# A Mamba-style scan with a mixture-of-experts block on one core: sigmoid by tanh, shorter softplus, and elementwise work moved from GpSimd

### What does this kernel compute?

```python
xn = (x - mean(x)) / sqrt(var(x) + 1e-5)               # x: 2 x 2048 tokens, 128 wide
out = x + scan_part(xn) + moe_part(xn)

# scan_part
dt = soft_clamp(softplus(x @ Wdt.T + bdt), 0.001, 0.1, 0.5)   # soft_clamp: a tanh, scaled and shifted
B, C = x @ WB.T, x @ WC.T                              # 16 wide
A = -exp(soft_clamp(A_log, -5, 5, 0.5))
h = exp(soft_clamp(dt * A, -8, 8, 0.5)) * h + dt * B * x      # step by step, 128 x 16 states
h = h * min(20 / (norm(h) + 1e-8), 1)
y = einsum('bdn,bn->bd', h, C) + Dp * x

# moe_part: 64 experts of width 64, 8 groups, 4 groups kept, 8 experts kept
scores = sigmoid(x @ router_w.T)
sfc = scores + correction_bias
tidx = top_k(sfc where the group is among the best 4 by the sum of its two largest, 8)
tw = scores[tidx]; tw = 2.5 * tw / (sum(tw) + 1e-20)
routed = sum over e of combine[:, e] * (relu(x @ up_w[e]) ** 2 @ down_w[e])
shared = relu(x @ shared_up_w) ** 2 @ shared_down_w
```

### What was edited?

The sigmoid of the router becomes tanh: `th = tanh(logit / 2)`, then VectorE makes `sfc` = th/2 + bias + 1/2 and `sig2` = th + 1, twice the score; the reciprocals and the 1 + exp copy are gone. The inverse root of the score starts from `sig2` and its correction step is two GpSimd products and one VectorE operation. The softplus is ln(1 + exp(min(z, 20))) in a Relu, an Exp and an Ln of ScalarE, with no absolute value, no positive part and no sum on GpSimd. `xn` is made by ScalarE with scale and shift per token, for which GpSimd computes `shift`; before, GpSimd made it (VectorE in the first chunk). The logits and B, C are copied out of PSUM by one operation. `rest` = Dp*x + DN is one VectorE operation that reads PSUM; before, ScalarE copied DN, GpSimd had multiplied Dp*x and added the copy twice. `xt` has two buffers now and `rest` one.

```diff
@@ -440,26 +444,19 @@
                     chain.wait(True)
-                    g.tensor_tensor(rstd[:, :], vare[:, :], halves[:, :], ALU.pow).then_inc(rstd_ready, 1)
-                if slot == 1 and pc:
-                    pool.wait_ge(rstd_ready, pc + 1)
-                    wait(pool, lgt_done, pc)
-                    alone(pool)
-                    for k in range(KB):
-                        i = g.tensor_scalar(xn[:, k, :], xs[:, k, :], mv[:, k, 0:1], rstd[:, k:k + 1],
-                                            ALU.subtract, ALU.mult)
-                    i.then_inc(xn_ready, 1)
+                    chain.then(g.tensor_scalar(shift[:, :], mv[:, :, 0], -1.0, None, ALU.mult))
+                    chain.then(g.tensor_tensor(rstd[:, :], vare[:, :], halves[:, :], ALU.pow))
+                    chain.wait(True)
+                    g.tensor_tensor(shift[:, :], shift[:, :], rstd[:, :], ALU.mult).then_inc(rstd_ready, 1)
                 if slot == 5:
...
                     pool.wait_ge(xhi_ready, pc + 1)
+                    if pc > 1:
+                        pool.wait_ge(rest_done, pc - 1)
                     alone(pool)
-                    chain.then(g.tensor_tensor(xt[:, :], x_hi[:, par(pc)].bitcast(F32),
+                    chain.then(g.tensor_tensor(xt[:, par(pc)], x_hi[:, par(pc)].bitcast(F32),
                                                x_lo[:, par(pc)].bitcast(F32), ALU.add))
-                if slot == 17:
-                    pool.wait_ge(zpos_ready, pc + 1)
-                    pool.wait_ge(log_done, pc + 1)
-                    g.tensor_tensor(poly[:, :], poly[:, :], zpos[:, :], ALU.add).then_inc(sp_ready, 1)
                 if slot == 18:
...
@@ -468,46 +465,33 @@
                 if slot == 19:
-                    pool.wait_ge(rootq_ready, 2 * pc + 1)
-                    pool.wait_ge(sig_one, pc + 1)
-                    g.tensor_tensor(rootq[:, :, :], rootq[:, :, :], sig1[:, :, :], ALU.mult).then_inc(roots_done, 1)
-                if slot == 21:
-                    pool.wait_ge(rootq_ready, 2 * pc + 2)
-                    g.tensor_tensor(root[:, :, :], root[:, :, :], rootq[:, :, :], ALU.mult).then_inc(roots_done, 1)
+                    pool.wait_ge(inv_ready, pc + 1)
+                    pool.wait_ge(sig_ready, pc + 1)
+                    chain.then(g.tensor_tensor(root[:, :, :], inv[:, :, :], sig2[:, :, :], ALU.mult))
+                    chain.wait(True)
+                    g.tensor_tensor(root2[:, :, :], root[:, :, :], inv[:, :, :], ALU.mult).then_inc(root_begun, 1)
                 if slot == 22:
                     pool.wait_ge(picked_ready, pc + 1)
-                    pool.wait_ge(roots_done, 2 * pc + 2)
+                    pool.wait_ge(root_ready, pc + 1)
                     wait(pool, ct_done, pc)
                     alone(pool)
-                    g.tensor_tensor(masked[:, :, :], picked[:, :, :], sig[:, :, :], ALU.mult).then_inc(psig_ready, 1)
+                    g.tensor_tensor(masked[:, :, :], picked[:, :, :], sig2[:, :, :], ALU.mult).then_inc(psig_ready, 1)
                     chain.then(g.tensor_tensor(cc[:, :, :].rearrange("p k (h s) -> p k s h", h=2),
...
                     alone(pool)
-                    chain.then(g.tensor_scalar(wsum[:, :], wsum[:, :], 1e-20, 1 / 2.5, ALU.add, ALU.mult))
+                    chain.then(g.tensor_scalar(wsum[:, :], wsum[:, :], 2e-20, 4 / 2.5, ALU.add, ALU.mult))
                     chain.wait(True)
...
                                     ALU.mult).then_inc(cc_ready, 1)
-                if slot == 12:
-                    pool.wait_ge(sig_ready, pc + 1)
-                    alone(pool)
-                    g.tensor_tensor(sfc[:, :, :], sig[:, :, :], cbias[:, :].unsqueeze(1).broadcast_to([P, KB, E]),
-                                    ALU.add).then_inc(sfc_ready, 1)
                 if slot == 25:
...
                     alone(pool)
-                    g.tensor_tensor(dtx_all[:, sl(pc)], dt_all[:, sl(pc)], xt[:, :], ALU.mult).then_inc(dtx_ready, 1)
-                if slot == 28:
-                    if not isinstance(pc, int) or pc > 1:
-                        pool.wait_ge(rest_kept, 16 * (pc - 1))
-                        alone(pool)
-
-                    g.tensor_tensor(rest[:, par(pc)], xt[:, :], dp[:, 0:1].broadcast_to([P, CT]),
-                                    ALU.mult).then_inc(rest_begun, 1)
+                    g.tensor_tensor(dtx_all[:, sl(pc)], dt_all[:, sl(pc)], xt[:, par(pc)], ALU.mult).then_inc(dtx_ready, 1)
...
@@ -515,22 +499,14 @@
-            def out_begin(c):
+            def out_sum(c):
                 wait(pool, yacc_done, (c + 1) * (N - 1))
-                pool.wait_ge(rest_begun, c + 1)
+                pool.wait_ge(rest_done, c + 1)
                 wait(pool, ot_done, c)
                 alone(pool)
-                g.tensor_tensor(ot[:, :], rest[:, par(c)], yacc[:, c % 2, :], ALU.add).then_inc(ot_begun, 1)
-
-            def out_end(c, last=False):
-                pool.wait_ge(dn_copied, c + 1)
-                pool.wait_ge(ot_begun, c + 1)
-                alone(pool)
-                if not last:
-                    g.tensor_tensor(ot[:, :], ot[:, :], zt[:, :], ALU.add).then_inc(ot_ready, 1)
-
-                g.tensor_tensor(rest[:, par(c)], rest[:, par(c)], zt[:, :], ALU.add).then_inc(rest_done, 1)
+                g.tensor_tensor(ot[:, :], rest[:, :], yacc[:, c % 2, :], ALU.add).then_inc(ot_ready, 1)
+
...
@@ -570,8 +544,9 @@
             for slot in range(SLOTS):
-                if slot == 12:
+                if slot == 1:
                     pool.wait_ge(w_late, 5 * 16)
+                    g.tensor_scalar(cbiash[:, :], cbias[:, :], 0.5, None, ALU.add).then_inc(bias_ready, 1)
                 prep(0, slot)
...
@@ -608,36 +582,29 @@
             def prep(pc, slot):
+                if slot == 2:
+                    act_e.wait_ge(rstd_ready, pc + 1)
+                    for k in range(KB):
+                        i = a.activation(xn[:, k, :], xs[:, k, :], ACT.Identity, scale=rstd[:, k:k + 1], bias=shift[:, k:k + 1])
+                    i.then_inc(xn_ready, 1)
                 if slot == 4:
...
                     act_e.wait_ge(lg_done, pc + 1)
-                    a.activation(logit[0:E, :], M[0:E, :], ACT.Copy).then_inc(lg_copied, 1)
                     wait(act_e, bc_stored, 32 * pc)
-                    a.activation(bc_all[E:E + 2 * N, :], M[E:E + 2 * N, :], ACT.Copy).then_inc(bc_ready, 1)
+                    a.activation(bc_all[:, :], M[0:E + 2 * N, :], ACT.Copy).then_inc(bc_ready, 1)
                 if slot == 9:
                     act_e.wait_ge(lgt_done, pc + 1)
-                    a.activation(sig[:, :, :].rearrange("p k e -> p (k e)"), M[:, 0:KB * E], ACT.Exp,
-                                 scale=-1.0).then_inc(sig_exp, 1)
-                    act_e.wait_ge(sig_exp, pc + 1)
-                    alone(act_e)
-                    a.activation(sig1[:, :, :], sig[:, :, :], ACT.Copy, bias=1.0).then_inc(sig_one, 1)
+                    a.activation(th[:, :, :].rearrange("p k e -> p (k e)"), M[:, 0:KB * E], ACT.Tanh,
+                                 scale=0.5).then_inc(sig_tanh, 1)
                 if slot == 11:
                     act_e.wait_ge(z_done, pc + 1)
-                    wait(act_e, sp_ready, pc)
-                    if pc > 1:
-                        act_e.wait_ge(rest_done, pc - 1)
-                    a.activation(zt[:, :], M[:, :], ACT.Identity, bias=bdt[:, 0:1]).then_inc(z_copied, 1)
-                if slot == 12:
+                    a.activation(zt[:, :], M[:, :], ACT.Relu, scale=-1.0, bias=zbias[:, 0:1]).then_inc(z_copied, 1)
+                if slot == 13:
                     act_e.wait_ge(z_copied, pc + 1)
-                    a.activation(wexp[:, :], zt[:, :], ACT.Abs).then_inc(act_prep, 1)
-                if slot == 13:
-                    act_e.wait_ge(act_prep, 2 * pc + 1)
-                    a.activation(wexp[:, :], wexp[:, :], ACT.Exp, scale=-1.0).then_inc(act_prep, 1)
-                if slot == 15:
-                    a.activation(zpos[:, :], zt[:, :], ACT.Relu).then_inc(zpos_ready, 1)
+                    a.activation(wexp[:, :], zt[:, :], ACT.Exp, scale=-1.0, bias=Z_TOP).then_inc(act_prep, 1)
                 if slot == 8:
...
@@ -646,29 +613,23 @@
                 if slot == 16:
-                    act_e.wait_ge(act_prep, 2 * pc + 2)
+                    act_e.wait_ge(act_prep, pc + 1)
                     alone(act_e)
-                    a.activation(poly[:, :], wexp[:, :], ACT.Ln, bias=1.0).then_inc(log_done, 1)
-                    act_e.wait_ge(sig_one, pc + 1)
-                    a.activation(root[:, :, :], sig1[:, :, :], ACT.Ln).then_inc(sig_log, 1)
+                    a.activation(soft[:, :], wexp[:, :], ACT.Ln, bias=1.0).then_inc(log_done, 1)
+                    act_e.wait_ge(sig_ready, pc + 1)
+                    a.activation(inv[:, :, :], sig2[:, :, :], ACT.Ln).then_inc(sig_log, 1)
```

(130 more changed lines are left out.)

11 lines of the change are left out of this document (1 added, 10 removed).

### Where does the old version spend its time?

One profiled execution on the slowest core, in us unless ns is written; L12 is line 12 of the kernel. 1 busy time (PEld: TensorE's weight loads), 2 busy tenths in 40 slices (PEclk: granted clock), 3 DMA queues, 4 the chain that ended last, 5 costly groups with the idle time before them and its releaser, 6 DMA issues.

```text
span 548.3 us, 7923 instructions
## 1 busy us (share of the span) xinstructions
PE 490.6 (89%) x1668; PEld 275.3 (50%) x1668; DVE 483.6 (88%) x1150; ACT 467.7 (85%) x922; POOL 472.2 (86%) x439
## 2 busy tenths in 40 slices
PE   2149699999899989999899989999899998999996
PEld 1025355564455544555455644565455644555552
DVE  3549699899999999999998999999999999989994
ACT  2768699898997999888998989889998989989872
POOL 2389989997899979999899978999799978979762
PEclk9999989999999999999999999999999999999999
DMA  8947776899768997898868897798868978788951
GB/s 200 308 158 266 252 262 204 303 336 304 267 223 306 304 312 220 264 364 298 284 204 308 328 320 230 236 366 273 305 216 264 375 290 271 233 308 332 375 186 39
DMA packets 65649, 149.32 MB, mean 272 GB/s; under 512 B 14048, under 2 KB 31040, under 8 KB 65600
## 3 DMA queue, kind: packets, MB, share of 16 engines
q1 hardware_dynamic: 63728, 147.07, 78.9%
q10 hardware_dynamic: 1872, 1.75, 1.0%
HBM read 143.03 MB, written 5.77 MB: 271 GB/s over the span
## 4 chain that ended last, share of the span: by engine, by line
POOL 44%; issue 25%; PE 14%; DVE 13%; DMA 2%; POOLq 1%; ACT 0%; SPq 0%; DVEq 0%; ACTq 0%
POOL yacc L552 16%; POOL bc_rows L543 8%; PE DN L1091 7%; POOL xn L449 4%; DVE g L837 3%; DVE relu L887 3%; DVE bc_rows L899 2%; PE U L1041 2%; PE U L1043 2%; PE U L1042 2%; DVE DC L947 2%; POOL xt L456 2%; POOL rstd L443 2%; POOL up_lo L515 1%; POOL rest L533 1%
## 5 line engine op out<-in xcount | busy, mean ns | idle before, releaser
L1091 PE MATMUL DN<-act,down 128*128 128x512 f32 x512 | 263.4, 597 | 1.4 <-ACT act L721 1.4
L721 ACT ACTIVATE act<-relu 128x512 f32<-128x512 f32 x272 | 169.0, 622 | 34.5 <-DVE relu L887 28.9
L887 DVE SCALAR_TENSOR_TENSOR relu<-U,gate_rows 128x512 f32<-128x512 f32 x256 | 173.9, 679 | 23.2 <-PE U L1043 10.0
L552 POOL TENSOR_TENSOR yacc<-yacc,bc_rows 128x512 f32<-128x512 f32 x120 | 154.0, 1283 | 40.2 <-DVE bc_rows L899 39.8
L1041 PE MATMUL U<-x_hi,up_hi 128*128 128x512 f32 x256 | 163.2, 638 | 23.3 <-DVE relu L887 22.1
L543 POOL TENSOR_TENSOR bc_rows<-dtx_all,bc_rows 128x512 f32<-128x512 f32 x128 | 164.8, 1288 | 0.4 <-DMA bc_rows<-bc_dram 0.4
L947 DVE TENSOR_TENSOR_SCAN DC<-DC,carry,bc_rows 128x512 f32<-128x512 f32 x96 | 123.0, 1281 | 0.0
L1091 PEld LDWEIGHTS DN<-act,down 128*128 128x128 f32 x512 | 95.9, 189 | 28.2 <-ACT act L721 5.9
L1041 PEld LDWEIGHTS U<-x_hi,up_hi 128*128 128x128 f32 x256 | 48.6, 190 | 109.2 <-DVE relu L887 77.7
L1043 PE MATMUL U<-x_hi,up_lo 128*128 128x512 f32 x256 | 102.0, 398 | 0.0
L1042 PE MATMUL U<-x_lo,up_hi 128*128 128x512 f32 x256 | 101.2, 395 | 0.0
(11 more groups left out here) (116 smaller groups left out, 491.9 us busy)
## 6 DMA issues: line engine op xcount, KB each, us to landing
bc_rows<-bc_dram SPq DMA_DIRECT2D x128, 512.0 KB, 5.8
gate_rows<-gate_dram SPq DMA_DIRECT2D x128, 512.0 KB, 5.6
xs<-in_L_attn_x SPq DMA_DIRECT2D x8, 256.0 KB, 5.3
down<-in_L_ffn_down_w SPq DMA_DIRECT2D x8, 256.0 KB, 4.9
xr<-in_L_attn_x SPq DMA_DIRECT2D x8, 256.0 KB, 9.1
rest_kept_dram<-rest SPq DMA_DIRECT2D x8, 256.0 KB, 6.4
out<-res SPq DMA_DIRECT2D x8, 256.0 KB, 4.4
dtx_all<-in_L_ffn_up_w SPq DMA_DIRECT2D x3, 512.0 KB, 5.9
```

The lines of the kernel that those rows point to most:

```text
L552: g.tensor_tensor(yacc[:, c % 2, :], yacc[:, c % 2, :], c_rows[:, (c * N + n) % BUFS, :], ALU.add).then_inc(yacc_done, 1)
L721: a.activation(act_at(c, slot), relu[:, slot % 2, :], ACT.Square).then_inc(sq_done, 1)
L887: v.scalar_tensor_tensor(out=relu[:, slot % 2, :], in0=U[slot % 2][:, :], scalar=0.0, in1=gate_rows[:, k // 2 % SBUFS, slot % 2, :], op0=A ...
L1091: mm(DN[:, :], w, act_at(c, slot), start=slot == 0, stop=slot == SLOTS - 1).then_inc(down_done, 1)
```

### What were the times without the change?

| | |
|---|---|
| median of three runs | 549.79 us (549.7 to 550.12) |
| the profiled execution, its own time | 550.03 us |
| its span in the trace | 548.3 us |
| TensorE (PE) busy | 490.6 us, 89% |
| VectorE (DVE) busy | 483.6 us, 88% |
| GpSimd (POOL) busy | 472.2 us, 86% |
| ScalarE (ACT) busy | 467.7 us, 85% |
| mean granted TensorE clock | 0.993 |
| GpSimd `rest<-xt,dp` L509, one of 8 | 1043 ns |
| GpSimd `sfc<-sig,cbias` L498, one of 8 | 733 ns |
| VectorE `relu<-U,gate_rows` L887, one of 256 | 679 ns |
| ScalarE `zt<-DN` L725, one of 8 | 598 ns |

### What was predicted before the run?

TensorE and VectorE, both nearly full, were taken as the bound. Gains of 12 (middle groups), 4 (first), 3 (ahead of it) and 0.7 us (end) make 19.7: 549.8 - 19.7 = 530.1; predicted 530.5 us, range 523 to 540.

### What happened to the run time?

Run time stayed within half a per cent, up by 0.37%.

The changed kernel takes 552.01 us, median of 20 runs (549.07 to 558.45), against 549.89 us before. The ratio is 1.0037, 95% interval 1.0019 to 1.0054: 2 us slower, where 530.5 us were forecast.

What follows compares the result with a forecast made beforehand.

Steps and rivals of the forecast that it cites:

- three VectorE operations of 256 columns at about 0.35 us each: In each group, VectorE gains three new 256-column operations at about 0.35 us each.
- VectorE's load falling by 0.3 us per chunk: In each group, VectorE loses 2.1 us of reciprocals and gains four operations, so its load falls by 0.3 us.
- the 0.68 that 512 columns were given: In each group, VectorE gains one 512-column operation, the addition out of PSUM, at about 0.68 us.
- most of GpSimd's relief lies off the path: GpSimd loses about 8.8 us per group against 0.4 for a shift, mostly off the path, as TensorE and VectorE stay full.
- 3 us ahead of the first chunk: Ahead of the first group, reciprocals, bias addition and handing over between engines lie in one chain; 3 us gained.
- 4 in it: First group, where TensorE idles 5.2 us in 65 and GpSimd also splits weights; 4 us gained.
- 2.0 in each of six middle chunks: Six middle groups gain 2.0 us each, 12 in all; TensorE's idle time there is 2.7 us in 65.
- 0.7 at the end: At the end of the run, 0.7 us gained.
- The waits of VectorE that the change took away: VectorE's waits before reciprocals and maxima, 7.5 and 7.3 us over eight groups, 0.9 each per group; up to 1.8 saved.
- ScalarE's term: In each group, ScalarE loses about 3.6 us of copies and gains 1.1.
- The way to the other side: ScalarE waiting for GpSimd's statistics and VectorE's PSUM addition cost 0.7 us per group net, giving 554 us; slower: chance 0.05.

### Why was the prediction wrong?

The prediction was 530.5 us (523 to 540; its terms add up to 530.1) and the kernel took 552.0, 2 us more than before. The main cause: two short VectorE operations that the change put into each chunk wait for GpSimd's running operation. With these two moved to ScalarE and GpSimd, and all else of the change kept, the kernel took 535.5 us.

**The step that failed: three VectorE operations of 256 columns at about 0.35 us each, and with them VectorE's load falling by 0.3 us per chunk.** They measured 0.49 us (the biased score `sfc`), 1.23 us (`th + 1`, a `tensor_scalar`) and 1.27 us (the root's step, two inputs in SBUF). Alone, the last two take 0.29 and 0.42 us, as seen ahead of the first chunk. Beside GpSimd they end 0.15 to 0.3 us after its operation of 1.3 to 1.4 us. Over the run that is 14.4 us of waiting that is booked as busy: (10.2 - 8 x 0.425) + (9.9 - 8 x 0.286). VectorE's busy time rose by 11.4 us, from 483.6 to 495.0. The trace of the kernel before had two warnings in it. A `tensor_scalar` of only 16 columns took 1.27 us beside a GpSimd operation, and one of 32 columns, 0.17 us in seven of its eight instances, took 1.12 us in the one that started beside a running GpSimd operation. The first of the two, and its neighbour:

```profile
11.45 1.27 DVE L791 TENSOR_SCALAR a<-dt_all 128x16 f32<-128x16 f32 x1
```

```profile
11.35 1.35 POOL L456 TENSOR_TENSOR xt<-x_hi,x_lo 128x512 f32<-128x512 f32 x1 [4.35 <-DVE x_lo L824]
```

The 0.35 is about half of the 0.68 that 512 columns were given, so it went by the number of columns; for the `tensor_scalar`, rows of the same form with the same neighbour would have given 1.1 to 1.3.

**It is the waiting, not the work.** With the two operations moved away and two 0.41 us reductions put on VectorE in their slots, which did not wait for GpSimd, the kernel took 538.2 us, 2.7 more than without them.

**A step that was missing: TensorE's clock.** TensorE idles 1.9 to 2.1 us where the relu stands behind the root's step, and in five of seven chunks its clock then fell to 1.2 GHz for 3.4 us (granted clock 0.982 over the run, against 0.993). Behind the two shortest gaps, 1.94 and 1.87 us, it did not. Chunks with such a stretch took 64.6 to 64.8 us, those without 63.6 and 63.8. With two spare matmuls in the gap, and the slow operations left alone, the clock held and the kernel took 546.4 us. So of the way from 549.9 us to 552.0, the rest of the change gives -14.4 us (535.5 - 549.9), the two operations where they stand +10.9 (546.4 - 535.5), and the half clock +5.6 (552.0 - 546.4). About 3.5 of the 14.4 is the clock too, by an estimate: the trace of the kernel before has a stretch of 6.8 us at 1.2 GHz in the first chunk, that of the kernel with both operations moved has none, and an execution of the kernel with the spare matmuls that had such a stretch took 549.95 us, where the median of that kernel is 546.4.

**The two waits are not worth the same.** With only the root's step moved the kernel took 538.3 us, with only `th + 1` moved 547.1. Both wait about 1 us per chunk, but the first stands ahead of the gap and brings the half clock; most of the second is slack.

**What bounds the kernel was right in kind.** The prediction said that TensorE and VectorE are both nearly full, so that most of GpSimd's relief lies off the path. GpSimd's busy time fell by 58 us, and its largest wait, for VectorE's product, grew from 39.8 to 86.2 us: the relief turned into waiting.

**The sizes of the gain, were there no waits.** The forecast was 3 us ahead of the first chunk, 4 in it, 2.0 in each of six middle chunks and 0.7 at the end, 19.7 in all. Timed by an operation that each preparation has once, the kernel without the two operations on VectorE gained 2.5 us ahead of the first such operation (21.2 to 18.7), 5.5 in the first chunk (51.2 to 45.6), 0.7 in the next, 1.3 in each middle chunk (63.4 to 62.1), and lost 0.8 at the end (96.2 to 97.0): 14.4 us by the medians.

The waits of VectorE that the change took away, ahead of the reciprocals and of the maxima, had been counted at 0.9 us each per group, a mean over eight groups. They were not alike. In the kernel before, the first chunk and a middle one show:

```profile
66.03 0.64 DVE L837 MAX8 g<-sfc 128x8 f32<-128x8 f32 x8 [4.49 <-POOL sfc L498]
...
248.84 0.96 DVE L829 RECIPROCAL sig<-sig 128x64 f32<-128x64 f32 x2 [0.35 <-ACT sig L626]
255.67 0.65 DVE L837 MAX8 g<-sfc 128x8 f32<-128x8 f32 x8 [0.35 <-POOL sfc L498]
```

In the middle chunks the two waits together were 0.7 to 1.1 us and not 1.8, so the 2.0 us per middle chunk was too much. In the first chunk GpSimd came late to the router's bias addition, VectorE waited 4.49 us for it, TensorE idled 4.55 us, and its clock fell within that gap, for 6.8 us. In the changed kernel, where VectorE makes that sum itself, the trace shows none of the three. By the estimate of 3.5 us for such a stretch this is the larger part of the gain in the first chunk; no run moved that addition alone.

ScalarE's term was mis-sized as well: the four normalisations there take 0.48 us each, 13.1 us over the run or 1.6 per group, where 1.1 had been counted. Their scale and bias are read per partition. The Trainium skill, page "ScalarE: Activation LUTs", section "What ACT_TABLE_LOAD costs", gives 186 ns plus 0.833 ns per column and 93 ns more for each such operand; an estimate from it for 128 columns is 0.48 us, and the trace agrees. Whether they cost anything was not tried.

**The way to the other side was the wrong one.** It named ScalarE's wait for statistics and the new addition out of PSUM. That addition took 0.75 us, near the 0.68 forecast, and no large wait of ScalarE for GpSimd appears in the trace.

### What carries over to other kernels?

Before work moves to VectorE beside a busy GpSimd, sort its operations by where the inputs lie: a `tensor_scalar` from SBUF to SBUF, or an operation with two SBUF inputs, can wait for a whole GpSimd operation (here 0.3 to 0.4 us became 1.2 to 1.4, and 5.4 where a `tensor_scalar` was passed over in a run of five). Look in the old trace for a short operation of that form with a duration far from that of its siblings, and compare its end with GpSimd's. A mean over instances that should be alike is not a cost until minimum and median agree (here 7.3 us of waiting over eight groups was 4.5 in one of them and about 0.3 in each middle one), and a delay ahead of a nearly full TensorE may cost more than itself: here TensorE's clock fell behind idle gaps of 2.05 to 2.12 us, at 1.1 us a time.

### What did the runs show of the hardware that was not expected?

- A VectorE `tensor_scalar` of 256 columns was passed over by four further GpSimd operations issued after it, 5.34 us at the least in seven instances and 10.1 us at the most; a `scalar_tensor_tensor` of the same size waited for the running one alone (1.42 us at most), and so did a `tensor_scalar` of the same size in the changed kernel (1.38 us at most). Two such additions per chunk made the kernel before 39 us slower.
- The contention goes both ways: the GpSimd operation beside or behind such a VectorE operation took 1.39 and 1.44 us instead of 1.29.
- Two unused matmuls per chunk, placed where TensorE idled, made the changed kernel 5.6 us faster.
- A `tensor_reduce` of the same 256 columns took 0.41 us beside a busy GpSimd.
